# What the load of a list's rows waits for in a mixture-of-experts kernel

### What is the reference?

```python
routing_probs = softmax(x @ gate_w.T)
topk_w, topk_idx = top_k(routing_probs, 4)
topk_w = topk_w / topk_w.sum(-1)
for e in range(16):                      # inner width 176
    h = silu(x @ w_gate[e].T) * (x @ w_up[e].T)
    acc += (h @ w_down[e].T) * combine[:, e]
out = x + shared + acc
```

### What does the change do?

SyncE waits, before it loads list j of group g into a buffer that group g - 2 used, for the copy of list j's places in group g - 2 (`put_set`, raised by one by VectorE's copy to `put_now`) instead of for the landing of that list's result scatter (`sent`, raised by 16 by the DMA).

```diff
                     at = sp.value_load(row, min_val=0, max_val=LISTED - P)
                     if not isinstance(g, int) or g >= 2:
-                        sp.wait_ge(sent[j], (g - 1) * 16)
+                        sp.wait_ge(put_set[j], g - 1)
                     sp.dma_start(xg[:, odd * GROUP + j, :], listed[bass.ds(at, P), :]).then_inc(got[odd * GROUP + j], 16)
```

### What does the profiler show before the change?

The page is one execution under the profiler, slowest core; times in us unless marked ns, Lnnn a source line. Parts: engine busy times, 40 slices in busy tenths (PEclk is TensorE's granted clock), DMA queues, the critical chain, the costliest instruction groups (busy, mean ns, idle before and its releaser), DMA issues.

```text
span 1227.2 us, 20863 instructions
## 1 busy us (share of the span) xinstructions
PE 949.4 (77%) x5544; PEld 814.6 (66%) x5545; DVE 725.1 (59%) x1702; ACT 489.7 (40%) x1023; POOL 525.9 (43%) x478
## 2 busy tenths in 40 slices
PE   4189989899899898998997827878878878878500
PEld 3177877788778777887786626777767767767500
DVE  4666848849568488495674764434434434434387
ACT  4345326244353262443531434444444444444300
POOL 4042457375474573754736362333333333333300
PEclk9599989999899899998998868999999999999855
DMA  7000011021020110210103392333333333333299
GB/s 299 19 1 18 18 48 47 17 77 34 10 84 17 43 51 17 77 34 9 69 18 119 131 299 81 97 103 88 92 100 90 92 102 91 94 91 92 86 403 356
DMA packets 65346, 110.87 MB, mean 90 GB/s; under 512 B 9850, under 2 KB 48639, under 8 KB 64800
## 3 DMA queue, kind: packets, MB, share of 16 engines
q1 hardware_dynamic: 47600, 70.42, 18.2%
q0 software_dynamic: 13104, 35.82, 8.0%
q10 hardware_dynamic: 4608, 4.20, 1.0%
HBM read 61.64 MB, written 50.86 MB: 92 GB/s over the span
## 4 chain that ended last, share of the span: by engine, by line
issue 27%; PE 21%; POOL 21%; DMA 18%; SPq 5%; DVE 4%; ACT 3%; POOLq 1%; DVEq 0%; ACTq 0%
PE ring L469 13%; DMA picked<-ysb,put_now 9%; POOL hid_lo L1291 8%; POOL listed L1346 7%; DMA xg<-listed 6%; PE scr L469 5%; POOL res L1339 3%; SPq L456 2%; PE ring L619 2%; SPq L458 2%; PE ring L639 1%; ACT ysb L857 1%; DMA eraw<-w_down 1%; DMA ain<-acc 1%; DMA wraw<-w 1%
## 5 line engine op out<-in xcount | busy, mean ns | idle before, releaser
L1353 POOL DMA_INDIRECT picked<-ysb,put_now x144 | 141.7, 984 | 287.9 <-ACT ysb L857 269.4
L1291 POOL TENSOR_TENSOR hid_lo<-hid,hid_hi 128x512 fp32r<-128x512 f32 x112 | 160.1, 1438 | 206.0 <-ACT hid_hi L711 205.6
L1229 DVE SCALAR_TENSOR_TENSOR eh<-eg,xg,ring 128x176 f32<-128x176 f32 x144 | 57.2, 397 | 174.8 <-ACT eg L843 174.8
L469 PE MATMUL ring<-y_hi,whi 128*128 128x512 f32 x256 | 109.0, 426 | 50.9 <-DVE hid L935 26.2
L1346 POOL DMA_INDIRECT listed<-xrow,slot_u x128 | 128.2, 1001 | 37.1 <-issue 37.1
L619 PE MATMUL ring<-ident,xg 128*128 128x128 f32 x288 | 59.5, 290 | 94.0 <-DMA xg<-listed 92.1
L469 PE MATMUL ring<-feat_hi,whi 128*128 128x512 f32 x288 | 117.1, 407 | 17.8 <-DVE hid L935 15.2
L469 PE MATMUL ring<-whi,hid_hi 128*128 128x256 f32 x448 | 127.6, 285 | 1.4 <-POOL hid_lo L1291 1.4
L469 PE MATMUL ring<-wlo,hid_hi 128*128 128x256 f32 x448 | 126.7, 283 | 0.0
L469 PE MATMUL ring<-whi,hid_lo 128*128 128x256 f32 x448 | 126.7, 283 | 0.0
L718 ACT ACTIVATE gate<-ring 128x512 f32<-128x512 f32 x112 | 66.0, 596 | 125.5 <-PE ring L469 125.5
(11 more groups left out here) (195 smaller groups left out, 2455.5 us busy)
## 6 DMA issues: line engine op xcount, KB each, us to landing
xg<-listed SPq DMA_DIRECT2D x144, 144.0 KB, 2.3
zin<-picked SPq DMA_DIRECT2D x32, 512.0 KB, 11.9
eraw<-w_up SPq DMA_DIRECT2D x16, 352.0 KB, 6.8
xin<-x SPq DMA_DIRECT2D x8, 512.0 KB, 3.5
acc<-x SPq DMA_DIRECT2D x8, 512.0 KB, 3.0
ain<-acc SPq DMA_DIRECT2D x32, 128.0 KB, 11.8
out<-ain ACTq DMA_DIRECT2D x32, 128.0 KB, 5.8
wraw<-w SPq DMA_DIRECT2D x3, 1024.0 KB, 10.0
```

The source lines that it names most:

```text
L469: mm = pe.matmul(out, lhs[a], rhs[b], start=first and n == 0, stop=last and n == 2)
L1229: V.scalar_tensor_tensor(eh[:, b, :], eg[:, b, :], xg[:, odd * GROUP + j, bass.ds(expert + WCOL, 1)], ring[:, 1, b, EI:2 * EI], ALU.mult, ...
L1291: G.tensor_tensor(hid_lo[:, f, :], hid[:, silu.events[turn.kind].index(event) % 2, :], hid_hi[:, f, :].bitcast(F32), ALU.subtract).then_in ...
L1353: G.indirect_dma_start(out=picked[0:PICKED, :], out_offset=bass.IndirectOffsetOnAxis(ap=put_now[:, at:at + 1], axis=0), in_=ysb[:, j, :], ...
```

### What were the times without the change?

| what | value |
|---|---|
| time, median of 3 | 1226.85 us (1222.99 to 1227.44) |
| profiled execution: its own time, its span | 1229.01 us, 1227.2 us |
| expert stage | about 747 to 1157 us |
| TensorE busy from 800 to 1157 us | 286.21 us of 357, clock 1.00, DMA share 0.31 |
| VectorE, ScalarE, GpSimd busy, same stretch | 145.72, 157.62, 123.27 us |
| load of `xg`, issue to landing, median on the page | 2.3 us |
| scatter to `picked`, issue to landing, median | 2.5 us |

### Faster or slower?

Run time went down by 6.3%.

The changed kernel takes 1148.57 us (median of four runs, 1147.21 to 1152.78) against 1227.12 us before: a ratio of 0.937 (95% interval 0.934 to 0.940), 78.5 us less. The prediction was 1168 us with a range from 1154: the direction was right, the gain a third larger than forecast and outside the range.

What follows compares the result with a forecast made beforehand. The prediction took TensorE, working in order and about 80% busy, to carry the expert stage. Its sum was 1226.9 - 68.5 (waits for `xg`) + 10 (given back), about 1168 us, between 1154 and 1190 us.

Steps and rivals of the forecast that it cites:

- two waits a group close a loop through scatter, landing, load, transposes: Expert stage: landings of scatters 0 and 1 hold back loads, so TensorE waits twice a group; lists 2, 3 in time.
- several us of slack, so the whole wait is removed: Expert stage: a load released by the `put_now` copy lands near 907.6, its transposes start at 916.8, so no wait remains.
- of its recorded idle time 68.5 us: Expert stage: TensorE's recorded idle time that ends with a landing load of `xg`, 68.5 us, taken as wholly removed.
- not all comes back, I take 10 us: Expert stage, between `up` and `down`: idle time hid silu, product, transposes, rounding; 10 us given back, 0.3 us a group.
- with TensorE above 90% busy the granted clock falls: Expert stage matmuls, 330 us: clock at 0.93 costs 25 us, giving 1193 us; about 0.8 gives 1240 us; no chance given.

Runs made afterwards that it cites:

- run 11: Not a run number: "in one run 11 us" means the changed kernel with the old wait put back for lists 2 and 3, 1159.57 us.

### Why the gain was larger than predicted

**Main cause.** The time fell because a list's load no longer stands behind the issue and landing of the result scatter two groups back. With the load held until the result copy of that list, one step ahead of the scatter, the kernel took 1148.44 us against 1148.57 for the change itself: the scatter and its landing are the whole gain, and the lead beyond that is worth nothing. The profile agrees: TensorE waited 68.5 us for loads of `xg` before and shows no such wait after; one group of four lists takes 9.22 us on average instead of 11.56.

The Trainium skill bears on this ("DMA: Bandwidth & Descriptors", section "Anatomy of one DMA — SWDGE (gpsimd) path"): a transfer has a fixed cost of about 2 us that does not grow with its size, most of it the wait until the last byte is confirmed in the target memory; by its fit an estimate for the scatter's 128 KB is 2.3 us. The trace agrees with the sum, with 2.4 us for a scatter that no load disturbed; how the 2.4 us divide, no run here shows.

**The step "two waits a group close a loop through scatter, landing, load, transposes": right.** Putting the old wait back for list 0 alone cost 34.4 us, for list 1 alone 56.3 us.

**The step "several us of slack, so the whole wait is removed": right.** In the changed kernel a load lands near 907.5 us whose rows are turned at 914.1.

**The step "of its recorded idle time 68.5 us": the term that was mis-sized.** The sum took recorded idle for lost time. Two neighbouring matmuls and the turning of rows, before:

```profile
903.88 0.32 PE L469 MATMUL ring<-ew_hi,xt_lo 128*128 x1
...
905.15 0.44 PE L619 MATMUL ring<-ident,xg 128*128 128x128 f32 x2 [0.95 <-DMA xg<-listed]
...
905.35 0.42 PE L469 MATMUL ring<-ew_hi,xt_hi 128*128 x1
...
905.61 0.32 PE L469 MATMUL ring<-ew_lo,xt_hi 128*128 x1
```

and after:

```profile
903.89 0.32 PE L469 MATMUL ring<-ew_hi,xt_lo 128*128 x1
...
904.05 0.38 PE L619 MATMUL ring<-ident,xg 128*128 128x128 f32 x2
...
904.19 0.41 PE L469 MATMUL ring<-ew_hi,xt_hi 128*128 x1
...
904.43 0.32 PE L469 MATMUL ring<-ew_lo,xt_hi 128*128 x1
```

Without a wait the next instruction starts 0.16 us after a matmul whose record lasts 0.32 us: the records overlap. A wait is recorded only from the modelled end on, so this one shows 0.95 us where the start came 1.11 us later (1.27 against 0.16). And the next two starts follow at 0.20 and 0.26 us instead of 0.14 and 0.24, a loss that is called the refill here. Added up over all matmul records of the stage, from start to start:

| from start to start | before | after | difference |
|---|---|---|---|
| hidden turn to row turn (lists 1, 3) | 60.0 us | 15.9 | -44.1 |
| `up` to row turn (lists 0, 2) | 45.8 | 11.4 | -34.4 |
| row turn to first `up` pass | 15.7 | 11.7 | -4.0 |
| first to second `up` pass | 55.2 | 53.9 | -1.3 |
| hidden turn to `down` | 10.1 | 14.1 | +4.0 |

The waits, the first two lines, cost 78.5 us, not 68.5, and the refills, the next two, 5.3 us more. (That the whole time fell by 78.5 us as well is chance.) The single lists say the same: 28.6 us of recorded idle were 34.4 us of time with the old wait put back for list 0 alone, and 47.4 were 56.3 with list 1 alone, where in three groups the granted clock fell to half, 1.2 GHz, and some 9 us go with it. With the old wait for lists 2 and 3 alone only 3.4 us were recorded where 11 were lost.

**The step "not all comes back, I take 10 us": also mis-sized.** The path between `up` and `down` did grow, by 4.0 us (the last line of the table), and the recorded wait for `ht_lo` stayed at 5.9 us. The new wait hides under the modelled ends as well: list 0's `down` now starts 0.14 us behind the end of its `ht_lo`, as the recorded waits do, where 1.52 us lay between before (medians). So the rows sum to 78.5 + 5.3 - 4.0 = 79.8 us, beside the 79.5 us by which the stage shortened, where the forecast had 68.5 - 10 = 58.5. Of the 21 us between them 10 are wait under the modelled ends, 5 refill and 6 the smaller giveback.

**The rival "with TensorE above 90% busy the granted clock falls": did not happen.** At 97% busy the granted clock was 1.00. The 0.93 of the dense stage is a mean of two levels: in that window of 100 us the clock stood at half in two stretches of 6.8 us, and at full speed otherwise. Why it fell there was not tried.

**What the forecast did not see: the loops are not separate.** The losses of the lists alone, 34.4, 56.3 and 11 us, sum to 102 us where all together cost 78.5, and still to 93 without the 9 us that go with the half clock: shorter loops hide behind the longest. The longest is list 1's: its scatter, landing, load and row turn take 5.8 us before, the way from there to its next scatter another 5.8, and the group is their sum. And it had been stretched: in the kernel before, list 0's load left 0.54 us after scatter 1, which then landed in 3.3 us instead of 2.4. When a load that nobody reads was sent at that moment, with list 1 alone on the old wait, the time rose to 1224.48 us; with the same load sent at another moment it was 1196.53 us. In the profiled executions of these two, the first has scatter to load 0.58 us longer and the group 0.57 us longer.

### What carries over to other kernels?

Free an input buffer when its last reader is done, not when the result made from it has landed: here the difference was one scatter, issue and landing, in a loop one group long. When a wait is to be removed, cost it by start-to-start times against an undisturbed neighbour, since the time lost was 15 to 20% above the recorded idle time here, and in one run 11 us where 3.4 were recorded. A buffer loop without recorded waits can still be the next limit, just behind the one that shows.

### What did the runs show of the hardware that was not expected?

- A scatter of 128 KB landed in 2.4 to 2.5 us (medians) where no load started within 0.8 us after it, and in 3.3 us where a 144 KB load started 0.54 us after it, although the DMA engines were only about a third busy (share 0.31) over the stage.
- The granted clock held 1.00 with TensorE busy 97% of the time, above the 0.93 at 90% of the dense stage.
- With the old wait for list 1 alone the granted clock fell to half three times in the expert stage, for 3.4, 3.4 and 6.9 us, during a TensorE wait for a load or within 0.5 us of its end; the waits were 2.5, 1.9 and 4.0 us long. A wait of 2.4 us in the same run and one of 3.0 us in the kernel before went without a fall, so no rule follows.
- Loads issued 0.5 to 0.65 us ahead of the scatter of the same list, for all lists, cost nothing: 1148.44 us.
